# A perceiver block on one core: expert outputs turned through HBM, the first batch's projections started behind the experts, the four combinations in a row

## The chip, the cores and the metric

One core of a Trainium2 chip runs the whole program. Five engines run side by side, each with its own instruction queue: TensorE (PE, with its weight loads as PEld), VectorE (DVE), ScalarE (ACT), GpSimd (POOL) and SyncE (SP, which issues all the DMAs here). They meet only at semaphores. The metric is the device time of one execution in microseconds (us); the kernel before has a median of 1178.94 us over three runs (1177.52 to 1180.02).

## What is computed

Two layers over x (8 batches x 64 tokens x 512 features, 512 rows in all) and a context of 8 x 1601 x 512. Every sub-layer reads the layer-normed x and adds its result to x:

```python
x = x + xattn0(norm(x), ctx)      # attention to the context
x = x + wkv_attention(norm(x))    # a scan over time
x = x + experts(norm(x))          # the stage that the change rebuilds
x = x + xattn1(norm(x), ctx)      # 16 heads, 1601 keys a batch: most of the time
x = x + window_attention(norm(x))
x = x + int8_linear(norm(x))
# experts: 32 groups of 16 tokens, 64 experts of inner width 64
logits = grouped @ controller + tie
perm   = (logits == max over the 16 tokens of the group)
sel    = the token that each expert takes from each group
inner  = relu(sel @ f1 + bias)             # per expert: 32 groups x 512 -> 64
inter  = inner @ f2                        # per expert: 32 groups x 64 -> 512
out    = inter put back to its token by perm ("the combination")
```

## The kernel before, in words

Each engine has one block with its instructions in program order; the text numbers lines as the profile does. Rows are kept as four tiles of 128 tokens (`tt` 0 to 3).

**Experts.** `inner` (L1084) multiplies, for each pair of experts and four blocks of features, a weight of 128 rows x 64 columns from `f1s` with 64 columns of `sel`: those of both experts of the pair, so half of every product is thrown away. VectorE adds the bias to the wanted halves, and relu follows (L1470, L1475); the unwanted halves of `inner` are zeroed once (L1462). `inter` (L1097) multiplies slices of `f2s` with `inner`, which gives features x (expert, group); 16 banks are copied out by VectorE and ScalarE alternately (`evacuate`, L444). The result lies the wrong way round for the combination, so 64 transposes (`intert`, L415) turn it, and 16 more banks are copied out as `intern` (rows: experts).

**Combination and norm.** `combination(tt)` (L1113) makes the bank `y3` of tile tt with four products. VectorE adds it to `X`, takes the statistics, ScalarE the square root (L832), VectorE the normed rows (L1393 to L813); TensorE transposes them (`norm_transposes`), ScalarE writes the high part (L846), VectorE the low part (`norm_low`, L854). `normed` interleaves these four tiles one by one; `running` (L873) puts multiplications without use into the waits.

**Queries and the first batch.** fp32 products of the second cross attention are made of three fp32r passes over high and low parts (`three_passes`, L431, 12 matmuls a bank). `q4` (four banks) needs all normed tiles and the split of `wq4` by GpSimd (L710, L712). Then the steps of `FIRST4` run on every engine: `k` jobs (keys of chunk c, feature block), `v` jobs (values of a tile of 128 keys), `h` (split of the next chunk into high and low). They use a ring of three banks in `SB` (`BK`, `RING4`). After them `BATCH4` runs for batches 0 to 6, each with the projections of the next batch between its attention steps, and `LAST4` for the last batch and the two sub-layers that follow.

**Banks and order.** The middle stages share four PSUM banks in the order of the list `JOBS`; a job waits until the job four places earlier has been read. SP issues its DMAs in program order: `f2s` early, `Wk4` and `Wv4` behind `inner`, `Wq4` and the row `bp` behind `inter`, the first chunks of the context behind `intert` (L638 to L646).

Of the kernel before, what the change touches and what calls it, by code (L numbers as in the profile page):

```python
# [6 lines left out]
ALU = mybir.AluOpType  # L7
ACT = mybir.ActivationFunctionType
AX = mybir.AxisListType
F32 = mybir.dt.float32  # L10
# [15 lines left out]
EP = E // 2  # L26
G = B * T // NE
# [138 lines left out]
FIRST4 = [("h", 0), ("q", 0)] + EARLY4 + [("g", 0)]  # L166
BATCH4 = [attention(LATE4 + EARLY4, begins=b == 0, ahead=b < B - 2) for b in range(B - 1)]
CONTROL4 = "sohgq-mbpzelRNrEUA0C"
# [79 lines left out]

def mid_jobs():
# [32 lines left out]
    add("intert", 16, "da")  # L282
# [11 lines left out]
def build(nc, x, ctx_, ctx_end, W0, vecs, Wk, Wv, Wr, Wo, ctrl, f1, f2, Wq4, Wk4, Wv4,  # L294
# [7 lines left out]
    with ExitStack() as es:  # L302
# [40 lines left out]
        tiecol = sb("tiecol", [E, 1])  # L343
# [5 lines left out]
        minus_round = sb("minus_round", [P, 1])  # L349

        SC = psum("SC", [P, 2048])
        SB = psum("SB", [P, 2048])
        BK = [SB[:, k * 512:(k + 1) * 512] for k in range(4)]

# [97 lines left out]
        def spread_choice(eng, tt, name):  # L452

            inc(eng.tensor_tensor(permb[:, tt, :, :], permn[:, tt, :].unsqueeze(2).to_broadcast([P, E, 8]),
                                  gmask[:, :].unsqueeze(1).to_broadcast([P, E, 8]), ALU.mult), name)

# [13 lines left out]
        def by_batch(v):  # L470
# [15 lines left out]
        inner = Z[:, 1, :].rearrange("p (a k) -> p a k", k=2 * G)  # L486
        sel = R3.rearrange("p a c n -> p (a c n)").rearrange("p (c e g) -> p c e g", c=NC, g=G)
        intert = view(24576, 8192, NC, G, E)
        intern = view(16384, 8192, G // 2, D)

# [5 lines left out]
        batch4 = KW + VALS  # L496
        keys = [view(u * batch4, KW, HP, HK) for u in range(2)]
        vals = [view(u * batch4 + KW, VALS, KT_N, D) for u in range(2)]
        free4 = 2 * batch4

        low = [R[:, free4 + k * 2048:free4 + (k + 1) * 2048] for k in range(2)]
        wraw = R3[:, 0], R3[:, 2]

        low_r = [float32r(f"low{k}", free4 + k * 2048) for k in range(2)]
        high_r = [float32r("high0", free4 + 4096), float32r("high1", LT_AT)]
        wlow = [float32r(f"wlow{w}", R3_AT + 2 * w * 2048).rearrange("p (c n) -> p c n", n=D) for w in range(2)]
        whigh = [float32r(f"whigh{w}", R3_AT + (2 * w + 1) * 2048).rearrange("p (c n) -> p c n", n=D) for w in range(2)]
        wq4 = view(14336, 2048, NC, D)
        wp4 = view(0, 2048, NC, D)

        wq4_low, wq4_high, norm3_low = (cols(float32r(*a)) for a in (("wq4_low", 14336), ("wq4_high", 0),
                                                                    ("norm3_low", 2048)))
        norm_high = cols(high_r[1])
# [21 lines left out]
        short_keys = view(free4 + 6144, HP * MR, HP, MR)  # L535

        short_words = view(free4 + 6144, HP * MR + T)
        sums_inv = view(free4 + 6144 + HP * MR + T, NC * T)
# [13 lines left out]
        dt = [view(a, 2048, NC, D) for a in (2048, 4096, 6144, 8192)]  # L552
        normed4 = view(10752, 3 * D, 3, D)
        on5 = view(12288, 512, 2, 256)
        v5 = R[:, free4:free4 + 4096].rearrange("p (b j n) -> p b j n", j=HP // 2, n=P)
        k5 = view(free4 + 4096, 2048, NC, B * T)
# [10 lines left out]
        wq8 = view(10240, 512).bitcast(mybir.dt.int8).rearrange("p (c n) -> p c n", n=D)  # L567
        wq32 = view(10240, 512).bitcast(mybir.dt.int32).rearrange("p (c n) -> p c n", n=D // 4)
        wqt = view(12800, 1024).bitcast(BF16).rearrange("p (c n) -> p c n", n=D)
        xqt = view(13824, 1024).bitcast(BF16).rearrange("p (c n) -> p c n", n=D)  # L570
        xq = view(14848, 2048, NT, D)
        y6 = view(16896, 2048, NT, D)
        wsrow = view(18944, 512)
        bqrow = view(19456, 512)
# [370 lines left out]
        def steps4(eng, run):  # L945

            run(FIRST4, None, None)
            for b in range(B - 1):
                run(BATCH4[b], b, b % 2)
# [882 lines left out]
```

## Time and profile before

| | |
|---|---|
| median of the runs | 1178.94 us (1177.52 to 1180.02) |
| the profiled execution | 1176.5 us |
| its span, first to last instruction | 1174.7 us |
| TensorE busy | 1133.5 us (96%) |
| share of the chain that ended last on TensorE | 88% |
| mean granted TensorE clock | 0.994 |

The rows below come from this one execution; their times are microseconds from the start of its span. A row of the timeline gives start, length, engine, line, operation and shapes; lengths of matmuls overlap, so the pace of a group is its length divided by its count. A row of a table by stretches gives, for each engine, its busy time and its count of instructions, then the granted clock (1.00 is 2.4 GHz, 0.50 is 1.2 GHz), the share of the DMA engines and their GB/s.

### The profile page before, as it was taken

How to read it: one execution, taken by the hardware profiler on the slowest of the kernel's cores; microseconds unless marked ns; L12 is line 12 of the kernel's file. 1: busy time of each engine (PE TensorE's matmuls, PEld its weight loads, DVE VectorE, ACT ScalarE, POOL GpSimd, SP SyncE). 2: the span in 40 equal slices, each digit the busy share in tenths (PEclk: the TensorE clock that was granted, in tenths of full speed). 3: DMA queues.
4: the chain of work that ended last, by engine and by line, in shares of the span. 5: the costliest groups of instructions: out<-in, count | busy, mean ns of one | idle time of the engine just before them, and what ended most of it. 6: DMA issues, size and time to landing. Idle time of an engine off the chain costs nothing.

```text
span 1174.7 us, 35100 instructions
## 1 busy us (share of the span) xinstructions
PE 1133.5 (96%) x16122; PEld 854.5 (73%) x16122; DVE 619.1 (53%) x977; ACT 432.8 (37%) x824; POOL 333.6 (28%) x364
## 2 busy tenths in 40 slices
PE   8988999999899999999999999999999999999896
PEld 5433454488688789788788888888888878856573
DVE  2011259555412655655655655655655565486667
ACT  1010153124333434443533534433533543435343
POOL 0000000025000242533344333424434342364512
PEclk9899999999999999999999999999999999999999
DMA  9999981254001101101100200200111110320000
GB/s 369 363 415 409 394 324 60 87 202 165 26 18 59 38 20 60 38 20 60 38 21 25 74 21 25 74 20 25 45 41 34 38 38 20 132 83 2 21 1 37
DMA packets 27620, 115.75 MB, mean 99 GB/s; under 512 B 2504, under 2 KB 3016, under 8 KB 22352
## 3 DMA queue, kind: packets, MB, share of 16 engines
q1 hardware_dynamic: 27472, 113.50, 26.1%
q8 instruction: 127, 2.08, 0.7%
q14 instruction: 21, 0.17, 0.0%
HBM read 112.44 MB, written 1.05 MB: 97 GB/s over the span
## 4 chain that ended last, share of the span: by engine, by line
PE 88%; DVE 5%; DMA 4%; issue 2%; ACT 1%; POOL 0%; SPq 0%; DVEq 0%; ACTq 0%; POOLq 0%
PE SB L431 50%; PE SB L422 7%; PE SC L1211 6%; PE SB L1240 4%; DMA R<-in_ctx_t 3%; PE SB L1276 2%; PE SC L996 2%; PE SC L1020 2%; PE SB L1084 1%; PE SB L1097 1%; PE SC L1203 1%; PE SB L1259 1%; PE SB L415 1%; PE SC L873 1%; PE SC L1220 1%
## 5 line engine op out<-in xcount | busy, mean ns | idle before, releaser
L1723 ACT COPY R<-SB 64x512 f32<-64x512 f32 (+1 forms) x224 | 116.3, 519 | 190.9 <-PE SB L431 189.0
L431 PE MATMUL SB<-high,whigh 128*128 128x512 f32 (+2 forms) x512 | 180.4, 352 | 1.0 <-ACT Z L444 1.0
L1526 DVE TENSOR_REDUCE LN<-SC 128x64 f32<-128x768 f32 x128 | 116.6, 952 | 119.8 <-PE SC L1211 119.7
L431 PE MATMUL SB<-high,wlow 128*128 128x512 f32 (+2 forms) x512 | 178.5, 349 | 0.0
L431 PE MATMUL SB<-low,whigh 128*128 128x512 f32 (+2 forms) x512 | 177.1, 346 | 0.0
L431 PE MATMUL SB<-wlow,high 128*128 128x512 f32 (+1 forms) x416 | 165.5, 398 | 0.0
L431 PE MATMUL SB<-whigh,high 128*128 128x512 f32 (+1 forms) x416 | 164.2, 395 | 0.0
L431 PE MATMUL SB<-whigh,low 128*128 128x512 f32 (+1 forms) x416 | 164.0, 394 | 0.0
L745 POOL TENSOR_TENSOR added<-LN 128x768 f32<-128x768 f32 x32 | 58.7, 1834 | 249.8 <-ACT LN L1755 249.8
L745 POOL TENSOR_TENSOR added<-Z 128x768 f32<-128x768 f32 x32 | 58.6, 1831 | 243.2 <-ACT Z L1755 243.2
L431 PEld LDWEIGHTS SB<-high,whigh 128*128 128x128 f32 x512 | 97.0, 189 | 13.6 <-issue 1.4
L431 PEld LDWEIGHTS SB<-high,wlow 128*128 128x128 f32 x512 | 97.0, 190 | 11.0
L431 PEld LDWEIGHTS SB<-low,whigh 128*128 128x128 f32 x512 | 96.8, 189 | 10.0
L1750 ACT COPY LN<-SC 128x128 f32<-128x128 f32 x64 | 17.0, 265 | 216.2 <-PE SC L1220 215.9
L1501 DVE COPY R<-SB 128x512 f32<-128x512 f32 (+1 forms) x104 | 71.1, 685 | 47.1 <-PE SB L431 46.1
L431 PEld LDWEIGHTS SB<-wlow,high 128*128 128x128 f32 (+1 forms) x416 | 76.8, 185 | 17.9
L431 PEld LDWEIGHTS SB<-whigh,low 128*128 128x128 f32 (+1 forms) x416 | 76.5, 184 | 18.0
L431 PEld LDWEIGHTS SB<-whigh,high 128*128 128x128 f32 (+1 forms) x416 | 76.8, 185 | 16.8
L1211 PE MATMUL SC<-qb,R 32*64 32x64 f32 x6144 | 87.1, 232 | 0.0
L1541 DVE TENSOR_TENSOR LN<-SC,LN 128x768 f32<-128x768 f32 x64 | 58.3, 952 | 50.1 <-ACT LN L1750 50.1
L1541 DVE TENSOR_TENSOR Z<-SC,LN 128x768 f32<-128x768 f32 x64 | 58.2, 950 | 42.8 <-ACT LN L1750 42.8
L1211 PEld LDWEIGHTS SC<-qb,R 32*64 32x64 f32 x6144 | 78.3, 130 | 0.0
(235 smaller groups left out, 1843.1 us busy)
## 6 DMA issues: line engine op xcount, KB each, us to landing
R<-in_ctx_t SPq DMA_DIRECT2D x32, 1024.0 KB, 6.0
R<-in_ctx SPq DMA_DIRECT2D x8, 3072.0 KB
R<-in_ctx_t SPq DMA_DIRECT2D x16, 644.0 KB, 7.0
R<-in_f SPq DMA_DIRECT2D x4, 2048.0 KB, 15.1
R<-in_f SPq DMA_DIRECT2D x1, 8192.0 KB, 25.0
R<-in_ctx_t SPq DMA_DIRECT2D x12, 512.0 KB, 3.6
R<-in_Wk SPq DMA_DIRECT2D x3, 1024.0 KB, 10.3
R<-in_Wv SPq DMA_DIRECT2D x3, 1024.0 KB, 8.8
```

Of the source, the lines that this page charges most:

```text
L422: last = pe.matmul(bk[:, :], lhs(k), rhs(k), start=k == 0, stop=k == NC - 1)
L431: last = pe.matmul(out_, lhs[a][:, k, :], rhs[b][:, k, :], start=n == 0, stop=n == 3 * NC - 1)
L745: inc(pool.tensor_tensor(added[:, :], p4_flat[w][0], p4_flat[w][1], ALU.add), "added4")
L996: last = pe.matmul(banks[w * T:(w + 1) * T, at + a:at + e], gt[:, k, p * P + w * T:p * P + (w + 1) * T], piece(slots[c][w], c)[:, k, a:e], ...
L1020: last = pe.matmul(banks[w * T:(w + 1) * T, out1_at], pt1[0:n, t, w * T:(w + 1) * T], cn[u][w][0:n, t, :], start=t == 0, stop=t == KT_N - 1)
L1211: last = pe.matmul(sc_half[g][64 * j:64 * j + 64, r, a * T:(a + 1) * T], keys[u][rows, x, a * P + 64 * j:a * P + 64 * j + 64], qb[rows, x, ...
L1240: last = pe.matmul(BK[3][j * HD:(j + 1) * HD, pairs * T:(pairs + 1) * T], vals[side][0:m, t, h * HD:(h + 1) * HD], probabilities, start=t ...
L1276: last = pe.matmul(bk[:, 0:at_.stop - at_.start], weight[:, k, ec * P:(ec + 1) * P], LT[:, k, at_], start=k == 0, stop=k == NC - 1)
L1501: inc(dve.tensor_copy(dst, src(BK[n])), f"read4_{n}")
L1526: inc(dve.tensor_reduce(tops[:, r * T:(r + 1) * T], sc_head[:, :, r, 0:6 * T].rearrange("p g (a q) -> p q g a", q=T), AX.XY, ALU.max), "ha ...
L1541: inc(dve.tensor_tensor(p4_half[x % 2][g], sc_half[g][:, :, 0:6 * T].rearrange("p r (a q) -> p r a q", q=T), top.unsqueeze(2).to_broadcast ...
L1723: last = act.copy(keys[nu][64 * half:64 * half + 64, pairs, first * P:first * P + full], src[:, :, 0:full])
```

## The change

Its parts, in the order of the program:

1. `inner` multiplies each expert with its own 32 columns only (`place_of` gives the expert's place in `sel`; the host permutes the controller's columns, and the tie becomes a row that `tensor_tensor` adds). The zeroing of `inner` is gone, bias and relu work on 32 columns an expert.
2. `inter` is formed the other way round: `inner` (64 rows x 32 groups) is the weight, `f2` (512 columns) streams. 64 products in eight rounds `m` of eight fill two banks a round, four experts to each 64-row half. 16 banks are copied out as before.
3. The 64 transposes and their 16 copies are gone. Each round is written to HBM (`scratch`, 8 DMAs of 512 KB); when all have landed, 32 DMAs of 64 partitions x 2 KB bring it back as `intern` with experts as rows. `Wq4` and `bp` are issued behind these.
4. The first chunk of the context, `Wk4` and `Wv4` are loaded behind the banks 0, 1, 2 of `inner`; their splits move: chunk 0 to ScalarE and VectorE inside `inner`, `Wk4` to ScalarE and GpSimd, `Wv4` to GpSimd.
5. `FIRST4` begins with the four `k` jobs of chunk 0 and three `v` jobs, on banks of `SC`; then come the four combinations in a row, the fourth `v` job, the four transposes, `q4`, and the rest as before. All multiplications without use from `inner` on are gone.
6. `three_passes` runs pass by pass over the four blocks, not block by block. Buffers in `R` have new places.

```diff
-FIRST4 = [("h", 0), ("q", 0)] + EARLY4 + [("g", 0)]
+FIRST4 = K0 + [("v", 0), ("v", 1), ("v", 2), ("c", 0), ("c", 1), ("c", 2), ("c", 3), ("v", 3), ("t", 0), ("t", 1),
+               ("t", 2), ("t", 3), ("h", 1), ("q", 0)] + REST4 + [("g", 0)]
...
-                k, (a, b) = n // 3, ((0, 0), (0, 1), (1, 0))[n % 3]
+                k, (a, b) = n % NC, ((0, 0), (1, 0), (0, 1))[n // NC]
...
+            sp.wait_ge(*filled("inner", 0))
+            load_chunk(0, 0)
+            sp.wait_ge(*filled("inner", 1))
+            inc(sp.dma_start(wraw[0], natural(Wk4)), "wk4_in", 16)
+            sp.wait_ge(*filled("inner", 2))
+            inc(sp.dma_start(wraw[1], natural(Wv4)), "wv4_in", 16)
+            for m in range(EM):
+                for r in range(2):
+                    sp.wait_ge(*readout("inter", 2 * m + r))
+                inc(sp.dma_start(scratch[:, m], inter[:, m]), "scratch_first" if m < 2 else "scratch_out", 16)
+            sp.wait_ge(sem("scratch_first"), 16 * 2)
+            sp.wait_ge(sem("scratch_out"), 16 * (EM - 2))
+            rows = scratch.rearrange("(j a r) m s d -> r (m s) j a d", j=4, r=2)
+            for a in range(G // 2):
+                for r in range(2):
+                    inc(sp.dma_start(intern[64 * r:64 * r + 64, a, :], rows[r, :, :, a]), f"intern_in{a // 4}", 16)
+            inc(sp.dma_start(wq4, natural(Wq4)), "wq4_in", 16)
...
-                            last = pe.matmul(bk[64 * r:64 * r + 64, j * 64:(j + 1) * 64],
+                            last = pe.matmul(bk[64 * r:64 * r + 64, j * G:(j + 1) * G],
                                              f1s[q][:, k, j * P + 64 * r:j * P + 64 * r + 64],
-                                             sel[:, k, 2 * (8 * q + j):2 * (8 * q + j) + 2, :],
+                                             sel[:, k, place_of(8 * q + j, r), :], start=k == 0, stop=k == NC - 1)
...
+            for m in range(EM):
+                if m % 2 == 0:
+                    pe.wait_ge(*readout("inner", m // 2))
+                bks = [open_bank(pe, "inter", 2 * m + r) for r in range(2)]
+                for j in range(4):
+                    for r in range(2):
+                        last = pe.matmul(bks[r][32 * j:32 * j + 32, :], inner[64 * r:64 * r + 64, 4 * m + j, :],
+                                         f2s[64 * r:64 * r + 64, 4 * m + j, :], start=True, stop=True)
...
             def combination(tt):
-                for i in range(4):
-                    pe.wait_ge(*readout("intert", 4 * tt + i))
+                pe.wait_ge(sem(f"intern_in{tt}"), 16 * 8)
...
-            normed(pe, 3, combination, (1.8, 1.2, 0.5, 1.8))
...
             for q in range(4):
+                if q == 3:
+                    dve.wait_ge(sem("high"), 1)
+                    low_part(dve, cols(low_r[0]), cols(low[0]), cols(high_r[0]), "split_first")
```

## Rows read from the trace of the kernel before

**Rows 1.** The page: the span, and the chain that ended last by engine.
```profile
span 1174.7 us, 35100 instructions
PE 88%; DVE 5%; DMA 4%; issue 2%; ACT 1%; POOL 0%; SPq 0%; DVEq 0%; ACTq 0%; POOLq 0%
```
**Rows 2.** Busy time by stretches: us, each engine (instructions), clock, DMA share, GB/s.
```profile
247.80:263.40 15.60, 15.30 (x512) 15.12 (x512) 5.58 (x10) 0.00 (x0) 0.00 (x0) 1.00 0.17 59
263.40:281.00 17.60, 17.39 (x533) 17.11 (x530) 6.80 (x11) 7.71 (x10) 5.23 (x2) 1.00 0.35 123
281.00:288.70 7.70, 7.46 (x68) 7.16 (x66) 5.14 (x8) 4.48 (x8) 6.52 (x3) 1.00 0.50 172
288.70:304.60 15.90, 12.97 (x103) 8.75 (x103) 12.73 (x30) 4.49 (x10) 3.90 (x2) 1.00 0.35 133
304.60:316.80 12.20, 11.17 (x49) 8.94 (x49) 5.55 (x8) 2.20 (x4) 0.00 (x0) 1.00 0.00 0
316.80:338.60 21.80, 21.80 (x96) 18.05 (x97) 4.18 (x4) 7.88 (x13) 0.00 (x0) 1.00 0.00 1
```
**Rows 3.** The chain that ended last, 240 to 345 us: start, length, what.
```profile
303.55 0.70 DVE norm_low L854
304.25 0.35 issue
304.61 11.18 PE SB L431 x48
...
316.80 28.39 PE SB L431 x124
```
**Rows 4.** Timeline of TensorE: small matmuls of four shapes, with their counts.
```profile
41.81 3.71 PE L976 MATMUL SB<-vcols,Z 128*128 128x1 f32 x32
234.26 2.27 PE L873 MATMUL SC<-ident 128*128 128x128 f32 x18
288.73 1.92 PE L1113 MATMUL SB<-R,Z 128*32 128x512 f32 x16
401.55 1.25 PE L1211 MATMUL SC<-qb,R 32*64 32x64 f32 x92
```
**Rows 5.** Copies out of PSUM by VectorE and ScalarE, 235 to 305 us, by form.
```profile
L444 DVE COPY R<-SB 128x512 f32<-128x512 f32 x16 | 11.1, 691 | 13.2 <-PE SB L1097 10.2 <-PE SB L415 3.0
L444 ACT COPY R<-SB 128x512 f32<-128x512 f32 x16 | 9.4, 586 | 29.2 <-PE SB L1097 25.8 <-PE SB L415 3.4
```
**Rows 6.** DMA issues: KB each, median us from issue to landing (Wq: 222 to 300 us).
```profile
R<-in_f SPq DMA_DIRECT2D x1, 8192.0 KB, 25.0
out<-X SPq DMA_DIRECT2D x4, 256.0 KB, 2.0
R<-in_Wq SPq DMA_DIRECT2D x1, 1024.0 KB, 5.1
```
**Rows 7.** Timeline of SP's queue: four issues in a row, at two places.
```profile
0.80 1.81 SPq L587 DMA_DIRECT2D X<-in_x  x4
158.33 4.39 SPq L631 DMA_DIRECT2D R<-in_f  x4
```
**Rows 8.** Timeline of VectorE in the norm behind the combinations.
```profile
289.87 0.69 DVE L1393 TENSOR_TENSOR X<-X,SB 128x512 f32<-128x512 f32 x1 [0.77 <-PE SB L1113]
292.68 0.67 DVE L1393 TENSOR_TENSOR X<-X,SB 128x512 f32<-128x512 f32 x1
295.42 0.68 DVE L854 TENSOR_TENSOR norm_low<-SB,high 128x512 fp32r<-128x512 f32 x1
```
**Rows 9.** Timeline of GpSimd: the split of the query weight.
```profile
285.95 1.89 POOL L710 CAST wq_high<-R 128x2048 fp32r<-128x2048 f32 x1 [1.10 <-DMA R<-in_Wq]
287.93 4.55 POOL L712 TENSOR_TENSOR wq_low<-R,wq_high 128x2048 fp32r<-128x2048 f32 x1
```
**Rows 10.** Busy time and granted clock behind L976 and behind a DMA wait.
```profile
44.00:45.00 1.00, 1.00 (x11) 1.00 (x11) 0.00 (x0) 0.00 (x0) 0.00 (x0) 1.00 0.97 418
46.00:47.00 1.00, 1.00 (x4) 0.42 (x6) 0.00 (x0) 0.00 (x0) 0.00 (x0) 0.50 0.97 418
51.00:52.00 1.00, 1.00 (x5) 0.30 (x3) 0.00 (x0) 0.00 (x0) 0.00 (x0) 0.50 0.71 257
117.00:118.00 1.00, 0.45 (x2) 0.33 (x4) 0.00 (x0) 0.00 (x0) 0.00 (x0) 0.50 1.00 418
121.00:122.00 1.00, 1.00 (x8) 0.31 (x4) 0.00 (x0) 0.00 (x0) 0.00 (x0) 1.00 1.00 403
1166.00:1168.00 2.00, 0.24 (x2) 0.06 (x1) 1.93 (x5) 0.72 (x1) 0.51 (x2) 1.00 0.00 0
```

More of the change, by code:

```diff
@@ L26 @@
 EP = E // 2
+EM = E // 8
 G = B * T // NE
@@ L455, in spread_choice, with low_part @@
                                   gmask[:, :].unsqueeze(1).to_broadcast([P, E, 8]), ALU.mult), name)
+        def low_part(eng, low_, raw, high, name):
+            for c in range(NC):
+                last = eng.tensor_tensor(low_[:, c, :], raw[:, c, :], high[:, c, :].bitcast(F32), ALU.subtract)
+            inc(last, name)
         def b4(bk):
@@ L658, in load_batch @@
             def load_batch(b):
-                for c in range(KC):
+                for c in range(b == 0, KC):
                     if c >= 2:
@@ L1101, in _ @@
[L1101 to L1105 removed]
+            for m in range(EM):
[6 more added lines that the diff above has]
+                                         f2s[64 * r:64 * r + 64, 4 * m + j, :], start=True, stop=True)
+                        if j == 3:
+                            last.then_inc(filled("inter", 2 * m + r)[0], 1)
@@ L1510, in run4 @@
                 for kind, x in steps:
-                    if kind == "v":
+                    if kind == "c":
+                        norm(dve, 3, add_row("y3"), tiles=range(x, x + 1))
+                    elif kind == "t":
+                        norm_low(dve, 3, x, norm3_low)
+                    elif kind == "v":
                         n = tile_keys(x)
@@ L1518, in run4 @@
                         split_low(x)
+                        if steps is FIRST4 and x == KC - 1:
+                            dve.wait_ge(sem("bp_in"), 16)
+                            for tt in range(NT):
+                                inc(dve.tensor_tensor(X[:, tt, :], X[:, tt, :], bprow, ALU.add), "xbp")
                     elif kind == "l":
@@ L1694, in _ @@
             sel_out(act, "a", act.copy)
-            for w, name in enumerate(("wk4_in", "wv4_in")):
-                evacuate(act, "a", "inter", inter_dst, range(8 * w, 8 + 4 * w))
-                act.wait_ge(sem(name), 16)
-                inc(act.copy(whigh[w], wraw[w]), "whigh")
-            evacuate(act, "a", "inter", inter_dst, range(12, 16))
-            evacuate(act, "a", "intert", lambda gp: (intern[:, gp, :], bank("intert", gp)[:, :]))
-            norm_act(act, 3)
+            act.wait_ge(sem("chunk_in0"), 16)
+            inc(act.copy(high_r[0], low[0]), "high")
+            act.wait_ge(*filled("inner", 1))
+            act.wait_ge(sem("wk4_in"), 16)
+            for c in range(NC):
+                inc(act.copy(whigh[0][:, c, :], wraw[0][:, c, :]), "whigh")
+            evacuate(act, "a", "inter", inter_dst)
             def run4(steps, b, u):
@@ L1746, in run4 @@
                     elif kind == "k":
+                        if steps is FIRST4 and (kind, x) == K0[2]:
+                            act.wait_ge(sem("scratch_first"), 16 * 2)
                         keys_out(*x)
```

226 lines of the change are left out of this document (111 added, 115 removed).

## The prediction, on record before the changed kernel was run

> **What bounds the kernel now.** I read the page first: TensorE holds 88% of the chain that ended last [rows 1], so a change pays only where it takes TensorE's work or waits off that chain. Then I cut the stretch around the change into stages [rows 2]. From the end of `inner` at 263.4 us to 338.6 us, where the first batch's chunk 0 is projected, there are 75.2 us: `inter` and its filler 17.6, transposes 7.7, combinations and norm 15.9, `q4` 12.2, eight `k` and `v` jobs 21.8. Two kinds of time show. In 281.0 to 288.7 TensorE only turns data. In 288.7 to 304.6 it is called busy for 13.0 us, but most of that is filler: VectorE is busy 12.7 of 15.9, and its last `norm_low` releases `q4` [rows 3]. So the norm is a VectorE chain with TensorE idle in substance, while 21.8 us of TensorE work that needs nothing from it stands behind it. After 316.8 the projections run without a gap [rows 3]. The change takes the turning off TensorE and puts 19 us of that work ahead of the norm, as cover for a round trip through HBM.
>
> **`inner`.** Its 512 records take 15.6 us [rows 2], 30.5 ns each or 61 ns for each of two column tiles. The moving side shrinks from 64 to 32 columns; the weights keep 64. Whether this pays is shown by two other shapes [rows 4]: 128x128 weights with 1 moving column run at 3.71/32 = 116 ns, with 128 moving columns at 2.27/18 = 126 ns. A 128th of the moving columns gained 8% or less, so the weight load sets the pace when the moving side is not longer than the weight is wide. Bounds: no gain, or half (7.1 us, if only the moving columns count). I take none, the end the rows are next to. The Trainium skill ("TensorE: Matmul & The Clock Gate", LDWEIGHTS) says that a load costs columns divided by 1.2 ns whatever the rows: 53 ns for 64 columns, against 61 measured. By it `inner` also stays near 14 to 15.6 us. `inner`'s zeroing and the shorter bias operations are off the path.
>
> **`inter`.** 64 products, 128 records of 512 columns. Four 128x32 tiles at once are shown by the combinations: 16 records in 1.92 us [rows 4], 0.9 us for two records on each of four tiles. A round of the new `inter` is two records on each of eight 64x32 tiles. Eight tiles at a time are shown only with short streams: 92 records in 1.25 us, 13.6 ns each [rows 4], beyond what four tiles would allow. So a round costs between 0.9 us (eight at once) and 1.8 (four). I take 0.95 and 7.8 us in all with the copies: VectorE takes 0.69 and ScalarE 0.59 a bank, side by side, one bank each a round [rows 5]. Upper bound 14.4. End: 263.4 + 7.8 = 271.2, where before the turned result was complete only at 288.7. The removed wait for bias and relu needs no filler: rounds 0 to 5 use banks of `inner` that are finished.
>
> **Cover.** Four `k` and three `v` jobs: 7 x 12 matmuls at 21.80/96 = 0.227 us [rows 2] = 19.1 us, to 290.3. Their operands: chunk 0, `Wk4`, `Wv4` are issued at about 251.9, 255.8 and 259.7 (quarters of `inner`) and each lands in 5.1 us [rows 6]; ScalarE's and GpSimd's splits, 1.9 and 4.6 us per weight as for `Wq4` [rows 9], give the keys' low part at about 267 and the values' at 275, against needs at 271.2 and 282. VectorE's split of chunk 0 stands ahead of `inner`'s last bias; it fits in the 3.9 us before that bank is full. Cost nothing; if a load is 4 us late, the keys wait for that time.
>
> **The round trip.** The first round's copy is done near 265, SP writes from about 265.4 on. 4 MB at the rate of `f2s` (8 MB in 25.0 us [rows 6]) is 12.5 us: all landed at 277.9. The only write in the trace, 256 KB in 2.0 us [rows 6], would give 32 us if the writes did not overlap; I take 12.5, because eight DMAs queue as the load's packets do. Then 32 loads: SP issues four small ones in 1.81 us [rows 7], 0.45 each, so 14.5 us, the last at 292.4 and landed 2 us later; one of larger size took 1.1 each (4.39 for four [rows 7]), upper bound 35 us. SP waits here with `Wq4`, `bp` and chunk 1 queued behind it. The first eight loads have landed by 283.6, before the first combination at 290.3. Against the halves speaks the Trainium skill ("DMA: Bandwidth & Descriptors", Rules for kernel authors): transfers to two partition halves serialize, and one of 128 partitions is better. By that rule of the Trainium skill half of the 14.5 us is wasted; the sum has all 32 in line already.
>
> **Combinations to `q4`.** From the first combination to VectorE's add are 1.14 us (288.73 [rows 4] to 289.87 [rows 8]). A tile without `norm_low` takes from 292.68 to 295.42 plus its tail, 2.83 us [rows 8]; four make 11.3. Then come the fourth value's copy (0.69), two `norm_low` of 0.69, and now a bank wait: transpose 2 needs the bank of transpose 0, which that first `norm_low` frees only after all four norms. Transpose 0.66, ScalarE 0.57, two more `norm_low`: 17.0 us in all against 15.9 before, ending at 307.3. The fourth combination waits for the bank of the second until 294.9 and for its loads until about 294.4: both under the norm of tile 0 to 2. The fourth `v` job lies there too.
>
> `Wq4` is the near tie: issued at 292.8, landed 297.9 [rows 6], split by GpSimd in 6.5 us as one piece [rows 9], somewhat more in eight pieces: 304.4 to 307. I take `q4` at 307.8. TensorE works about half of the time from 291 to 308 and the filler is gone. A pure wait of 3.9 us cost the clock for about 4 us (0.50 at 117 to 118, 1.00 at 121 to 122), while a stretch with 0.24 of 2 us busy kept it [rows 10]. Between nothing and 2 us lost; I take 0.9.
>
> `q4` 11.2 [rows 3]: 307.8 + 11.2 + 0.9 = 319.9, and the rest of `FIRST4` starts there. Chunk 1 lands near 303, its split ends by 311. Before it started at 338.6. **Sum: 18.7 us won.** The pass order and new places in `R` are costed at nothing: the paces of all three passes are alike in the trace (0.227 us with the same weight or another). From 319.9 on the jobs, banks and chunk loads follow as before, TensorE bound.
>
> 1176.5 (the profiled execution; 1174.7 of span and 1.8 around) - 18.7 = 1157.8. The median lies 2.4 us above that execution, so **1160 us**.
>
> **Rivals.**
> 1. *The round trip or `Wq4` ends last by several us.* The slack is about 1 us; from then on every us counts. With writes halfway between the bounds (22 us) `q4` moves by 9: 1169. For it: no row shows a long write. Against: the load of `f2s` moved 335 GB/s with its start and end in the time [rows 6]. 0.20.
> 2. *Slower: SP's queue.* If each half costs the 1.1 us of [rows 7] (35 us instead of 14.5) and the writes run at 21 us, `q4` starts 28 us late: 1188. It decides from 19 us of excess on, 46 us for the trip instead of 27. By the Trainium skill ("DMA: Bandwidth & Descriptors", Anatomy of one DMA) a DMA has a fixed 2 us; in series that would be an estimated 64 us and more for the 32, and the time 1210. Against: the four loads at 0.80 are issued 0.45 apart. 0.07.
> 3. *TensorE takes longer in the experts.* `inter` at four tiles: 6.6 us more, 1167. Or the clock: 3.7 us of matmuls with one moving column were followed by a clock of 0.50 for over 5 us, though TensorE was busy throughout [rows 10]; if 32 columns on 64 wide weights do the same after the first quarter of `inner`, 11 us more, 1171. 0.12.
> 4. *`inner` halves:* 7 us earlier, everything behind it too: 1153. 0.08.
> 5. *No change:* the early jobs don't start because an operand is late by their whole length; nothing in the rows points there. 0.02, 1179.
>
> **How the numbers follow.** The forecast has 0.51, its own bounds 1156 to 1165. The range takes in rival 4 and rivals 1 and 3 for the most part: 1152 to 1171. Faster by over 0.2% (2.4 us, about what a measurement of this kernel can tell) is the forecast, rivals 3, 4 and nearly all of 1: 0.90; within 0.2%: rival 5 and a tail, 0.03; slower: 0.07.
>
> **What would show it.** Right: 512 records of `inner` still in 14 to 16 us; `inter` near 8; the projections following it without a gap; the first combination released by TensorE's own order and not by a DMA; `q4` released by `norm_low` or by GpSimd near 308; the rest of `FIRST4` at about 320; from there on the same spacing as before. Wrong: a TensorE wait on `intern`, writes landing after 285, SP's issues over 0.6 us apart, a granted clock of 0.50 in `inner`, or a longer period in the batches, which would mean that the pass order or the new places matter.

## The result, and the profile after

The changed kernel takes 1174.81 us (median of 12 executions, 1173.23 to 1178.38), the kernel before, measured beside it, 1178.59 (1177.07 to 1181.07). The ratio is 0.9969, with a 95% interval of 0.9959 to 0.998: faster by 3.8 us, where 18.7 were forecast. The time lies above the range given (1152 to 1171). The profiled execution took 1177.08 us with a span of 1174.7.

The page of the changed kernel, its span and the chain that ended last by engine, answers to [rows 1]:
```profile
span 1174.7 us, 34108 instructions
PE 86%; DMA 5%; DVE 4%; issue 2%; SPq 2%; POOL 1%; ACT 0%; DVEq 0%; ACTq 0%; POOLq 0%
```
TensorE has 2 points less of the chain, and SP's queue (SPq) has appeared with 2%. The table of stretches, which answers to [rows 2], shows where (columns: window, length, busy time of TensorE, its weight load, VectorE, ScalarE and GpSimd with instruction counts, granted clock, DMA share, GB/s):
```profile
247.41:255.74 8.33, 8.33 (x276) 8.22 (x276) 1.23 (x4) 0.00 (x0) 0.00 (x0) 1.00 0.66 231
255.74:257.74 2.00, 0.00 (x2) 0.00 (x1) 0.21 (x1) 1.61 (x1) 0.00 (x0) 0.87 0.57 173
257.74:270.54 12.80, 12.80 (x244) 12.74 (x250) 4.78 (x6) 2.47 (x5) 5.00 (x4) 0.50 0.42 139
270.54:280.27 9.73, 9.44 (x130) 2.10 (x129) 5.88 (x10) 4.28 (x8) 7.34 (x8) 0.81 0.61 240
280.27:299.40 19.13, 19.13 (x84) 15.66 (x84) 1.94 (x4) 5.07 (x9) 0.00 (x0) 1.00 0.66 217
299.40:321.39 21.99, 12.08 (x62) 6.12 (x61) 13.52 (x30) 4.53 (x9) 7.51 (x9) 0.77 0.68 220
321.39:334.14 12.75, 12.75 (x49) 10.39 (x50) 3.68 (x3) 0.82 (x2) 0.00 (x0) 0.87 0.01 1
```
The first three rows are `inner`. Its first 276 records run at 30.2 ns, as before. Then TensorE does nothing for 2.00 us, and the other 236 records take 12.80 us, 54 ns each, at a granted clock of 0.50 (1.2 GHz). The fall lies inside the stop, whose own clock is 0.87. So `inner` takes 23.1 us instead of 15.6. Row four is `inter`, row five the seven early `k` and `v` jobs, row six the combinations and the norm, row seven `q4`.

The chain that ended last in the changed kernel, which answers to [rows 3] (start, length, what), shows what stands ahead of `q4`:
```profile
247.41 8.33 PE SB L1130 x275
255.74 2.00 issue
257.74 12.80 PE SB L1130 x236
270.54 9.49 PE SB L1141 x127
280.06 0.70 DVE R L457
280.78 6.29 DMA inter_rows<-R
287.13 0.57 SPq L678
...
307.50 5.90 DMA R<-in_Wq
...
313.45 2.48 POOL wq_high L745 x4
...
316.01 4.98 POOL wq_low L749 x4
```
The chain doesn't pass through the early jobs at all: it goes from `inter` through the writes, SP's 32 load issues, the transfer of `Wq4` and GpSimd's split of it. TensorE's own rows in that stretch (timeline; in brackets the idle time ahead and who ended it) tell the same:
```profile
299.50 1.92 PE L1151 MATMUL SB<-R,Z 128*32 128x512 f32 x16
304.44 1.44 PE L1151 MATMUL SB<-R,Z 128*32 128x512 f32 x8 [3.02 <-DMA R<-inter_rows]
309.48 1.93 PE L1151 MATMUL SB<-R,Z 128*32 128x512 f32 x8 [3.60 <-DMA R<-inter_rows]
321.39 1.46 PE L444 MATMUL SB<-norm_high,wq_high 128*128 128x512 f32 x4 [2.24 <-POOL wq_low L749]
```
The third and fourth combination wait for the loads, and `q4` for the split.

The forecast against the trace, in us of the span:

| | before | forecast | after | late by, in this step |
|---|---|---|---|---|
| end of `inner` | 263.4 | 263.4 | 270.5 | 7.1 |
| early `k` and `v` jobs start | – | 271.2 | 280.3 | 1.9 |
| their end | – | 290.3 | 299.4 | 0.0 |
| `q4` starts | 304.6 | 307.8 | 321.4 | 4.5 |
| rest of `FIRST4` starts (before: as much done) | 338.6 | 319.9 | 334.1 | 0.7 |

Of 18.7 us, 14.2 are lost by then and 4.5 are left. `inner` itself started 0.4 us earlier in this execution (247.41 against 247.81), which the table counts in the change's favour. The first score product of the batches starts at 375.75 us, before at 380.47 (4.72 earlier), the last at 1091.95, before at 1095.75 (3.80 earlier).

### The profile page after: what moved, and what is told of

The parts are those of the page before. It is cut to its first block, busy times and chain, and to the rows that moved or that the text cites. A ratio compares the mean times of both kernels' runs of the same rounds, so it can differ in the third digit from the quotient of the medians.

```text
span 1174.7 us, 34108 instructions
## 1 busy us (share of the span) xinstructions
PE 1124.3 (96%) x15602; PEld 835.0 (71%) x15602; DVE 612.2 (52%) x967; ACT 427.4 (36%) x818; POOL 338.3 (29%) x380
## 4 chain that ended last, share of the span: by engine, by line
PE 86%; DMA 5%; DVE 4%; issue 2%; SPq 2%; POOL 1%; ACT 0%; DVEq 0%; ACTq 0%; POOLq 0%
PE SB L444 45%; PE SB L435 7%; PE SC L1254 6%; PE SB L1283 4%; DMA R<-in_ctx_t 3%; PE SC L444 3%; PE SB L1319 2%; PE SC L1043 2%; PE SC L1067 2%; PE SB L1130 2%; SPq L678 2%; PE SC L1246 1%; PE SB L1302 1%; PE SB L1327 1%; PE SC L1263 1%
## 5 line engine op out<-in xcount | busy, mean ns | idle before, releaser
L1763 ACT COPY R<-SB 64x512 f32<-64x512 f32 (+1 forms) x196 | 101.9, 520 | 149.4 <-PE SB L444 147.7
L792 POOL TENSOR_TENSOR added<-LN 128x768 f32<-128x768 f32 x32 | 58.8, 1838 | 251.3 <-ACT LN L1801 251.3
L444 PE MATMUL SB<-whigh,low 128*128 128x512 f32 (+1 forms) x376 | 106.2, 397 | 0.0
L444 PE MATMUL SB<-high,whigh 128*128 128x512 f32 (+2 forms) x448 | 106.0, 352 | 0.0
L444 PE MATMUL SB<-wlow,high 128*128 128x512 f32 (+1 forms) x376 | 105.9, 397 | 0.0
L444 PE MATMUL SB<-whigh,high 128*128 128x512 f32 (+1 forms) x376 | 105.9, 397 | 0.0
L444 PE MATMUL SB<-high,wlow 128*128 128x512 f32 (+2 forms) x448 | 104.6, 349 | 0.0
L444 PE MATMUL SB<-low,whigh 128*128 128x512 f32 (+2 forms) x448 | 103.9, 348 | 0.0
L444 PEld LDWEIGHTS SB<-high,whigh 128*128 128x128 f32 x448 | 75.7, 189 | 12.0
L444 PEld LDWEIGHTS SB<-high,wlow 128*128 128x128 f32 x448 | 75.7, 191 | 8.4
L444 PEld LDWEIGHTS SB<-low,whigh 128*128 128x128 f32 x448 | 74.4, 189 | 9.5
L444 PEld LDWEIGHTS SB<-wlow,high 128*128 128x128 f32 (+1 forms) x376 | 68.1, 184 | 16.4
```

The lines of the kernel that those rows point to most:

```text
L792: inc(pool.tensor_tensor(added[:, :], p4_flat[w][0], p4_flat[w][1], ALU.add), "added4")
L1763: last = act.copy(keys[nu][64 * half:64 * half + 64, pairs, first * P:first * P + full], src[:, :, 0:full])
```

## The experiments

Times after `inner`'s start are used below, since that start moves by up to 2.7 us from one execution to another (246.19 to 248.88). In the changed kernel `q4` starts 73.98 us after it, by the forecast 60.0. All versions but the repeat and the last one were executed once, and executions of the changed kernel lie up to 5 us apart (1173.23 to 1178.38), so the stages of the traces are compared and not the totals.

**What takes `inner`'s clock.** Theory: two things together, a stop of TensorE that the early loads cause, and the 32 moving columns of the stream around it. Rival: the narrow stream alone, as rival 3 had it.

First, the three loads issued only when `inner` is complete, with their splits behind the copies of `inter`:
```diff
-            sp.wait_ge(*filled("inner", 0))
+            sp.wait_ge(*filled("inner", 3))
             load_chunk(0, 0)
-            sp.wait_ge(*filled("inner", 1))
             inc(sp.dma_start(wraw[0], natural(Wk4)), "wk4_in", 16)
-            sp.wait_ge(*filled("inner", 2))
```


> The changed kernel with chunk 0, Wk4 and Wv4 issued only when all of inner is filled (their splits moved behind the copies of inter on ScalarE and VectorE), so that no data DMA of the program runs during inner. Theory A, the loads hold up TensorE's instruction stream: the 2.0 us gap inside inner is gone, the granted clock stays 1.00 and inner takes 15.5 to 16 us instead of 23. Theory B, 32 moving columns on 64 wide weights do not hold the clock: the clock falls to 0.50 within inner all the same and inner takes over 20 us. By both the first keys start 8 to 12 us after inter, so the time of the whole is no better than that of the changed kernel.

Measured: 1176.76 us. Timeline of TensorE, the late loads, and below it the stretch of `inner`:
```profile
248.42 4.51 PE L1128 MATMUL SB<-R 128*64 128x32 f32 x148 [0.31 <-ACT R L967]
253.43 11.35 PE L1128 MATMUL SB<-R 128*64 128x32 f32 x364 [0.51 <-issue]
264.71 8.03 PE L1139 MATMUL SB<-R,Z 64*32 64x512 f32 x128
282.16 1.22 PE L444 MATMUL SC<-high,whigh 128*128 128x512 f32 x2 [9.42 <-POOL wlow L770]
```
```profile
248.42:264.78 16.36, 15.69 (x520) 15.34 (x527) 2.15 (x6) 0.00 (x0) 0.00 (x0) 1.00 0.16 56
```
`inner` 16.4 us, no stop behind record 276, clock 1.00 in all of it; `inter` 8.0 us. So 32 moving columns alone don't bring the clock down (nor does the stop of 0.51 us behind record 148), and the loads do cause the long stop. The splits that moved with them don't: in the changed kernel ScalarE hasn't begun one when TensorE stops (0.00 in the first row of `inner` above), and VectorE's comes later still, at 265.0. The keys pay for it: they start 9.4 us later than TensorE could.

Second, the same loads as in the changed kernel, but 64 moving columns again (half of the products go unused; VectorE's bias takes the wanted halves, which is not shown):
```diff
-                            last = pe.matmul(bk[64 * r:64 * r + 64, j * G:(j + 1) * G],
+                            first_ = place_of(8 * q + j, 0)
+                            last = pe.matmul(bk[64 * r:64 * r + 64, j * 2 * G:(j + 1) * 2 * G],
...
-                                             sel[:, k, place_of(8 * q + j, r), :], start=k == 0, stop=k == NC - 1)
+                                             sel[:, k, first_:first_ + 5:4, :], start=k == 0, stop=k == NC - 1)
```


> The changed kernel with 64 moving columns in inner again (both experts of a pair, half of the product unused) and the loads where the change put them. Theory A, loads and gap alone bring the clock down: gap of about 2 us and a clock of 0.50 behind it as in the changed kernel, inner 22 to 24 us. Theory B, the narrow stream is what does not hold or restore it: with or without the gap the clock stays at 1.00 or is back within 4 us, inner takes 16 to 20 us, and q4 starts 4 to 7 us earlier than in the changed kernel (321.4).

Measured: 1173.84 us. Timeline of TensorE with 64 columns, the two stretches of `inner` around the end of the stop, and VectorE's low part of chunk 0 in the same kernel:
```profile
251.13 3.95 PE L1131 MATMUL SB<-R 128*64 128x64 f32 x128 [0.17 <-issue]
257.06 3.94 PE L1131 MATMUL SB<-R 128*64 128x64 f32 x127 [1.97 <-issue]
262.15 3.37 PE L1131 MATMUL SB<-R 128*64 128x64 f32 x109 [1.15 <-issue]
269.88 8.70 PE L1142 MATMUL SB<-R,Z 64*32 64x512 f32 x112 [3.33 <-DVE Z L1520]
```
```profile
246.42:257.06 10.64, 8.49 (x277) 8.24 (x277) 2.28 (x6) 1.87 (x1) 0.00 (x0) 1.00 0.65 205
257.06:265.52 8.46, 7.31 (x244) 7.11 (x251) 4.98 (x5) 2.20 (x5) 4.53 (x4) 1.00 0.65 224
```
```profile
262.34 6.16 DVE L473 TENSOR_TENSOR low<-R,high 128x512 fp32r<-128x512 f32 x4
```
The stop of 1.97 us is there, and the clock stays at 1.00 through it and to the end of `inner`. It takes the stop and the narrow stream together. Over all the profiled executions it is the same: in seven with 32 columns and a stop of 1.18 to 2.00 us the rest of `inner` ran at 0.50 or 0.51, in four with 64 columns and stops of up to 1.97 us all of it at 1.00. In the kernel before, the matmuls with one moving column that rival 3 points to were followed by a stop too, of 0.45 us, with the clock at 1.00 ahead of it and at 0.50 behind it [rows 10]:
```profile
45.98 7.51 PE L996 MATMUL SC<-R,LT 128*64 128x512 f32 x20 [0.45 <-DVE exb L444]
```
A second loss shows here: VectorE's four low parts took 6.16 us beside GpSimd's split, and the last bias of `inner` stood behind them, so that `inter` waited 3.33 us. The 4.0 us that `inner` gained (19.1 against 23.1) were mostly given back there: `q4` starts 72.90 us after `inner`'s start, 1.1 earlier and not the expected 4 to 7.

Third, with the turned write (below), only chunk 0 during `inner`, `Wk4` and `Wv4` behind it, and ScalarE's split of `Wk4` behind its copies of `inter`:
```diff
             load_chunk(0, 0)
-            sp.wait_ge(*filled("inner", 1))
+            sp.wait_ge(*filled("inner", 3))
             inc(sp.dma_start(wraw[0], natural(Wk4)), "wk4_in", 16)
-            sp.wait_ge(*filled("inner", 2))
```


> The kernel with the turned write (16 writes of 64 partitions, 4 loads), and in it only chunk 0 is loaded during inner; Wk4 and Wv4 are issued when inner is complete, and ScalarE's splitting of Wk4 stands behind its copies of inter. Theory A (TensorE's instructions come as packets of 16 KB through the same 16 DMA engines, one for each 128 records of inner; the packet due during chunk 0's transfer comes late, TensorE runs dry for 2 us, and after that the narrow stream doesn't bring the clock back): the gap stays after 276 records, 1.7 to 2.0 us, the clock falls to 0.50, inner takes 21 to 23 us as before. Theory B (it takes the second load, Wk4, queued behind the first at the same moment): no gap, clock 1.00 throughout, inner 16.0 to 16.8 us. In both the first keys start about 17.4 us after inner's end as in the kernel with all three loads behind inner, so by A about 8 us later than in the changed kernel and by B 1 to 2 us later. Time by A 1177 to 1180, by B 1170 to 1172.

Measured: 1180.51 us, with the keys 15.9 us behind `inner`'s end. Table of stretches, chunk 0 alone:
```profile
247.01:256.31 9.30, 8.43 (x276) 8.23 (x276) 1.22 (x4) 0.39 (x1) 0.00 (x0) 1.00 0.62 215
256.31:257.49 1.18, 0.01 (x1) 0.00 (x1) 0.21 (x1) 1.18 (x1) 0.00 (x0) 0.97 0.00 0
257.49:270.29 12.80, 12.80 (x244) 12.74 (x250) 3.13 (x6) 0.33 (x1) 0.00 (x0) 0.50 0.01 3
```
One load is enough; a stop of 1.18 us is too. It falls at the same record. The clock then stays at 0.50 with DMA idle (0.01), so it isn't traffic that holds it down.

Why record 276 = 148 + 128? The DMA view has a queue of kind "instruction". In the stretch of 5.9 us behind its packet at 251.1 us the kernel with late loads has the next packet of 16 KB; in the like stretch behind the one at 249.3 the changed kernel has none, while chunk 0 is in transfer (first the late loads, 251.3 to 257.2, then the changed kernel, 249.5 to 255.4; columns: packets, MB, share of 16 engines):
```profile
q8 instruction: 1, 0.02, 0.9%
q1 hardware_dynamic: 8, 0.01, 0.6%
```
```profile
q1 hardware_dynamic: 186, 1.13, 56.5%
```
Read in steps of 0.2 us, the packets start 4.0 us apart with late loads (251.1, 255.1, 259.1), which is the 128 records' own pace of 3.9. In the changed kernel the second comes 6.2 us behind the first (249.3, 255.5), 2.2 late: the stop is 2.00. With chunk 0 alone 5.4 (249.9, 255.3), 1.4 late: 1.18. So the packets are read as TensorE's instructions: they come through the same DMA engines as the data, and a stream of 30 ns records has too little in hand when a transfer stands ahead of them. Their number fits as well: 127 packets on this queue before and 122 after, while TensorE's matmuls and weight loads, 256 to a packet, make 126.0 and 121.9. That the loads bring the stop about is shown by the late loads; that they do it by way of these packets is argued from times and counts, since no row names the engine that a packet is for. The Trainium skill ("Runtime: NRT & Kernel Launch", Instruction fetch mechanics) has the blocks of 16 KB and 256 instructions, as here 128 weight loads and 128 matmuls; it calls their cost mostly hidden, and these rows show 1.2 to 2.0 us that are not.

**The round trip.** Theory: SP's 32 issues and `Wq4` behind them make `q4` late. First `Wq4` ahead of the 32 loads:
```diff
+            inc(sp.dma_start(wq4, natural(Wq4)), "wq4_in", 16)
             for a in range(G // 2):
...
-            inc(sp.dma_start(wq4, natural(Wq4)), "wq4_in", 16)
```


> The changed kernel with the load of Wq4 issued ahead of the 32 loads of intern instead of behind them. Theory: q4 is late only because Wq4 stands behind 32 issues of 0.64 us. Then Wq4 is split by 302 and q4 starts when the norm chain lets it, at 315 to 317 instead of 321.4, 4 to 6 us won. Rival: the last of the 32 loads and the norm chain behind the fourth combination are as late as Wq4, and q4 starts within 1.5 us of 321.4.

Measured: 1175.19 us; `q4` 74.27 us after `inner`'s start, no gain. `Wq4` was split by 302, but the last load landed at 311.64, the fourth combination started at 311.69, and now VectorE's `norm_low` released `q4`. The order doesn't matter while the 32 issues take 20.3 us.

Then the rows turned in the write: 16 writes, each of every second partition, and four loads of 128 partitions with 8 KB in each in place of 32:
```diff
-                inc(sp.dma_start(scratch[:, m], inter[:, m]), "scratch_first" if m < 2 else "scratch_out", 16)
+                for r in range(2):
+                    inc(sp.dma_start(scratch[r, m].rearrange("s j a d -> (j a) s d"), inter[r:P:2, m]),
+                        "scratch_first" if m < 2 else "scratch_out", 16)
...
-            for a in range(G // 2):
-                for r in range(2):
-                    inc(sp.dma_start(intern[64 * r:64 * r + 64, a, :], rows[r, :, :, a]), f"intern_in{a // 4}", 16)
+            for tt in range(NT):
+                inc(sp.dma_start(intern[:, 4 * tt:4 * tt + 4, :], rows[:, 4 * tt:4 * tt + 4]), f"intern_in{tt}", 16)
```


> The changed kernel with the turn done on the write: 16 writes of 64 partitions (256 KB each) into an HBM tensor that already has the order of intern, and 4 loads of 128 partitions x 8 KB (1 MB each) instead of 32 of 128 KB; Wq4 stays behind the loads. Theory, SP's price per DMA: the loads are issued in 2 to 3 us instead of 20.3, the last combination no longer waits for a DMA, Wq4 is issued near 290 and q4 starts at 308 to 313 (8 to 13 us earlier). Rival, the rate through HBM (205 GB/s were seen during the 32 loads): 4 MB still take 20 us, intern and Wq4 land where they did, and q4 starts within 3 us of 321.4.

And the same with 32 loads again, each on 128 partitions with 1 KB (the changed kernel: 64 with 2 KB); the cut is against the version with four loads:
```diff
-            for tt in range(NT):
-                inc(sp.dma_start(intern[:, 4 * tt:4 * tt + 4, :], rows[:, 4 * tt:4 * tt + 4]), f"intern_in{tt}", 16)
+            for a in range(G // 2):
+                for h in range(2):
+                    inc(sp.dma_start(intern[:, a, 256 * h:256 * h + 256], rows[:, a, 256 * h:256 * h + 256]),
+                        f"intern_in{a // 4}", 16)
```


> The kernel with the turned write, in which the result comes back in 32 loads again, but each on all 128 partitions with 1 KB in each (the changed kernel: 64 partitions with 2 KB in each; both 128 KB). Theory A (SP's price for one load sets the pace): 0.5 to 0.64 us apart, 16 to 20.3 us for the 32, about 200 to 260 GB/s; Wq4 issued 14 to 18 us later than in the kernel with 4 loads, q4 73 to 75 us after inner's start, time 1173 to 1176. Theory B (the halves of 64 partitions set it, since each feeds only half of the ways): 10 to 11 us at 390 to 420 GB/s, q4 69.5 to 71 after inner's start, 1170 to 1172.

Measured: 1170.75 and 1171.84 us. SP's queue (start, length of the group of issues, count) in the changed kernel, then with four loads, then with 32 of 128 partitions:
```profile
273.24 8.45 SPq L672 DMA_DIRECT2D inter_rows<-R  x8
287.13 20.33 SPq L678 DMA_DIRECT2D R<-inter_rows  x32
```
```profile
273.94 12.47 SPq L673 DMA_DIRECT2D inter_rows<-R  x16
288.97 2.05 SPq L679 DMA_DIRECT2D R<-inter_rows  x4
```
```profile
289.15 15.05 SPq L680 DMA_DIRECT2D R<-inter_rows  x32
```
A load is issued in 0.64 us in the first, 0.51 in the second, 0.47 in the third. With four loads every combination runs without a wait for data, `norm_low` releases `q4`, and it starts 69.45 us after `inner`'s start, 4.5 earlier: the whole loss of this step, though less than the 8 to 13 expected. With 32 full loads it starts at 71.94. Neither price alone explains the 20.3 us: the count costs most of it (15.05 for 32 against 2.05 for four), the halves the other 5.3 (the order of the rows in HBM changed with them; that wasn't tried by itself). The Trainium skill's rule on halves, cited in the prediction ("DMA: Bandwidth & Descriptors", Rules for kernel authors), held in direction: 0.17 us a load, not half.

**What the batches gave back.** Theory: the pass order or the new places cost 0.9 us from the first to the last score product (716.20 us against 715.28). The old pass order everywhere:
```diff
-                k, (a, b) = n % NC, ((0, 0), (1, 0), (0, 1))[n // NC]
+                k, (a, b) = n // 3, ((0, 0), (0, 1), (1, 0))[n % 3]
```


> The changed kernel with one edit: the three passes of a product run in the old order again (high by high, high by low, low by high for each of the four contraction tiles), everywhere. In the changed kernel's trace the first score product of each head starts 4.72 us before the old kernel's at the first head of the first batch and only 3.80 us before it at the last head of the last: 0.11 to 0.13 us are given back in each batch. If the pass order is the cause, the distance from the first to the last of these starts is the old kernel's again, 715.28 us, against 716.20 in the changed kernel, and about 0.9 us are won in all; if the new places in SBUF are the cause, the distance stays at 716.1 to 716.3. The front is as in the changed kernel to within 0.5 us: 2 us gap in inner, clock 0.50 behind it, inner 23 us; the first keys need the low part 1.5 us earlier than with the new order, which is ready anyway. Time 1173 to 1176.

Measured: 1177.29 us, distance 716.78, no shorter than with the new order. Nothing speaks for the order as the cause. The changed kernel itself once more:

> The changed kernel itself once more. If the 0.9 us that the batches gave back belong to the kernel (its places or its order), the distance from the first to the last score product is 716.2 us again; if they belong to one execution, it is 715.0 to 715.5 as in four of its relatives. The clock at the product with Wo, 0.57 in its first trace and 1.00 in some relatives, may come out either way. Inner 23 us with a gap of 1.7 to 2.0 us, 32 loads in 20.3 us, q4 73.5 to 74.5 us after inner's start. Median 1173 to 1176.

Measured: 1175.22 us (6 executions), ratio 0.9971, 95% interval 0.996 to 0.9982. The distance is 715.32 this time: the 0.9 us belong to an execution and not to the kernel. The end differs as well. The product with `Wo` at about 1100 us took 3.60 us before, 5.85 in the first trace of the changed kernel and 4.75 in the second, by the clock (the stretch 1096 to 1104 of before, of after, and of after once more):
```profile
1096.00:1104.00 8.00, 6.71 (x158) 4.25 (x141) 7.44 (x13) 2.62 (x5) 6.17 (x7) 1.00 0.01 2
```
```profile
1096.00:1104.00 8.00, 6.81 (x22) 3.52 (x21) 6.37 (x12) 3.14 (x6) 5.61 (x8) 0.57 0.00 1
```
```profile
1096.00:1104.00 8.00, 6.73 (x34) 3.55 (x36) 6.29 (x12) 3.38 (x7) 5.78 (x8) 0.79 0.00 1
```
Ahead of it lies another stop. The last score product runs in one piece before; in the changed kernel TensorE stops behind 86 of its 92 records, for 1.39 us, with no data transfer under way (the end of the score product before, then after):
```profile
1095.89 1.26 PE L1211 MATMUL SC<-qb,R 32*64 32x64 f32 x92
```
```profile
1094.63 0.34 PE L1254 MATMUL SC<-qb,R 32*64 32x64 f32 x6 [1.39 <-issue]
```
Three of the traces lack this stop (before, and the two versions with spare products below), and in them `Wo` takes 3.60 us; in the ten with it, of 0.98 to 1.56 us, `Wo` takes 3.60 to 5.85. The stop and the slower product are 3.6 us together, nearly all of the 3.80 by which the last score product starts earlier, and the two profiled spans are equal at 1174.7. When such a stop costs the clock and when not wasn't tried.

**Both losses mended.** The turned write, 64 moving columns, and VectorE's low part ahead of `inner`'s third bias instead of its fourth:
```diff
-                if q == 3:
+                if q == 2:
                     dve.wait_ge(sem("high"), 1)
```


> The kernel with the turned write and with inner's moving side at 64 columns again (half of the products are not used), and VectorE's low part of chunk 0 stands ahead of inner's third bias and not its fourth. By the theory that the 2 us gap and the narrow stream together bring the clock down, and that the low part behind GpSimd's splitting held inter back in the earlier wide run: the gap of 2 us stays, clock 1.00 in all of inner, 17.5 us from inner's start to its end; low part from 257.1 to 260.6, under inner's third bank; inter follows at once, 8.0 to 9.0 us; first keys 26 to 27 us after inner's start (33.0 in the kernel with the turned write alone), q4 62 to 63 us after it (69.45), time 1163 to 1165. If the low part holds up inner's third bias and by it inter, 2 to 3 us more. Against the theory: clock 0.50 in inner with 64 columns too, q4 at 68 to 70, 1170.

Measured: 1165.44 us; `inner` 18.7 us at clock 1.00 with stops of 0.43, 1.42 and 1.15, first keys 28.1 and `q4` 64.93 us after `inner`'s start (62 to 63 expected). The low part now takes 2.50 us, since GpSimd isn't at work beside it (6.16 above). The clock theory held; `inner` was 1.2 us longer than expected because of the third stop, and `inter` 9.1 us because it still waits 0.49 us for the bias.

On top of it, spare products of 128 columns between the transposes of the norm, where TensorE waits for VectorE, and the old pass order in the batches alone:
```diff
                         norm_transposes(pe, 3, x)
+                        if x % 2:
+                            free = bank4(REST4[0])
+                            for _ in range(15 if x == 1 else 6):
+                                pe.matmul(free[:, 0:P], ident[:, :], ident[:, :], start=True, stop=True)
```


> The kernel with the turned write, inner at 64 columns and the low part ahead of inner's third bias, and two edits more that lie in other stretches. First, TensorE runs 15 spare products of 128 columns behind the second and 6 behind the fourth transpose of the norm, where it otherwise waits for VectorE: if the wait is what takes the clock to 0.50 in q4, q4 runs at 1.00 and takes 11.2 us in place of 13.7, 2.5 us earlier from then on; if the fillers get in the way of the transposes, q4 starts up to 1 us later. Second, the old pass order in the batches alone (the first batch's projections and q4 keep the new one): the distance from the first to the last score product is 715.3 us if the order is the cause of the loss there and 716.2 if not. Time 1160 to 1162 with both, 1163 to 1165 with neither.

Measured: 1160.03 us. The norm's end and `q4`, with four loads and no spare products, then with them:
```profile
309.80:317.42 7.62, 1.97 (x10) 1.61 (x9) 5.39 (x11) 3.54 (x6) 2.29 (x3) 0.68 0.26 89
317.42:331.10 13.68, 13.68 (x49) 11.06 (x50) 3.67 (x3) 1.30 (x2) 0.00 (x0) 0.80 0.00 0
```
```profile
303.40:310.77 7.37, 5.92 (x53) 5.60 (x51) 5.76 (x12) 3.55 (x6) 2.76 (x3) 1.00 0.28 102
310.77:321.74 10.97, 10.97 (x49) 9.09 (x50) 3.67 (x3) 1.18 (x2) 0.00 (x0) 1.00 0.00 0
```
`q4` took 13.68 us with four loads and 12.44 in the version that this one is built on (clock 0.80 and 0.88); with the spare products it takes 10.97 at 1.00, and it starts no later, 63.93 us after `inner`'s start. The distance in the batches was 715.89, between the two values expected, so it tells nothing of the pass order, as the repeat above explains. The last version has the changed kernel's own pass order everywhere:

> The turned write, inner at 64 columns, the low part of chunk 0 ahead of inner's third bias, the spare products between the transposes of the norm, and the changed kernel's own pass order everywhere. If the four causes found so far (the clock in inner, SP's 32 issues with Wq4 behind them, the low part next to GpSimd's splitting, the clock in q4) are the loss, the time is the forecast's: q4 starts 63 to 65 us after inner's start and takes 11.0 to 11.3 us, first to last score product 715.0 to 715.8 us, median 1158 to 1162. If the look at the sister kernel (1160.03) was a lucky one, 1163 to 1166.

Measured: 1160.15 us (median of 5, 1159.56 to 1162.57), ratio to the kernel before 0.9843, 95% interval 0.9829 to 0.9856. `q4` starts 64.64 us after `inner`'s start and takes 11.1; the first score product starts at 363.60, 16.9 us earlier than before, or 15.3 counted from `inner`'s start. In the profiled execution (1162.57, the longest of the five) the batches took 718.32, outside what was expected: the clock was 0.83 at 1009 to 1019 us. So the change, with these mends, gives about what was forecast for it without them: 18.8 us between the medians, by the forecast 18.7. That the two are so near is luck in part, since the trace places 15.3 us in the stages that the forecast was about.

## Why the prediction was wrong, point by point

- **`inner` at 15.6 us: the step that failed.** The pace was right: 30.2 ns a record with half the moving columns, so halving gained nothing, as the prediction took it (rival 4 fell; half of 15.6 us would be 7.8, where the prediction has 7.1). The Trainium skill's price of a weight load, cited there, agrees: 60 ns for a record on each of two column tiles, against its 53. What it didn't price is the three loads, put among the records. It asked whether the operands would be there in time, but not what their transfers do to TensorE: a stop of 2.00 us and a clock of 0.50 behind it, 7.1 us at the end of `inner`. The clock's fall stood among the rivals (rival 3, 11 us from the first quarter on). It came behind 276 of the 512 records, and by another cause: not the short stream by itself, which kept 1.00 with late loads, but the stream with a stop in it. Behind L976 TensorE wasn't busy throughout either: a stop of 0.45 us lay there, just ahead of the stretches that [rows 10] shows at 0.50.
- **`inter` at 7.8 us: right in kind.** Eight tiles at once run, 8.0 us at a full clock (late loads). In the changed kernel it took 9.5, starting at clock 0.50. "Rounds 0 to 5 use banks that are finished" was wrong: the second round takes banks 2 and 3 of `inter`, which are `inner`'s banks 2 and 3, so it waits for the last bias. It cost 0.4 to 0.8 us in the last three versions and 3.3 where the low part stood ahead.
- **Cover: right.** 19.13 us against 19.1, without a gap, all operands in time. With `inner` late the keys had 9 us more than planned. The operands would have been there without it: the keys' low part was done at 266.2 us, chunk 0's at 268.6 and the values' at 278.1, against the needs at 271.2 and 282 in the plan.
- **The round trip: a term mis-sized.** Writes: from first issue to landing 13.8 us against 12.5, near. Loads: 0.64 us each, not 0.45, since the row taken [rows 7] was of loads with 128 partitions; 20.3 us in place of 14.5. `Wq4` behind them was issued 14.7 us later than forecast (307.50 against 292.8), and `q4` followed 13.9 us behind that (forecast 15.0, by the norm): 13.6 late, 4.5 more than the 9.1 brought along. The prediction named 0.6 us as a sign; it bounded the price at 1.1 and still took the low end.
- **Rival 1** (the trip or `Wq4` ends last) therefore came true as well, with 4.5 us instead of 9, and by the price of the loads and not by long writes. Rival 2 fell: 0.64 us a load and not 1.1, writes 13.8 us and not 21. Nor did the loads cost 2 us each in series, as its sentence on the Trainium skill ("DMA: Bandwidth & Descriptors", Anatomy of one DMA) reckons; that section is about DMAs that GpSimd issues. On SP a load landed 2.7 us after its issue (median), but the issues were 0.64 us apart. Each rival was given its chance as the only one; the time for both together, 1160 + 7.1 + 1.9 + 4.5 + 0.7 = 1174.2, stood in no sentence, and the range ended at 1171.
- **Combinations to `q4` at 17.0 us: right** where loads don't interfere: 17.2 with four loads (300.22 to 317.42), 17.3 in the last version. **The clock loss of 0.9 us in `q4`** was 1.6 in the changed kernel (12.75 against 11.18 [rows 3]) and 2.5 with four loads, where TensorE idles longer.
- **Pass order and new places at nothing:** borne out to within what differs between executions. That the rest follows "as before" was not so at the end: the stop in the last score product and the slower `Wo`, 3.6 us in the profiled execution, stood in the forecast at nothing.
- **The range:** it was built from single failures, though two of them were independent and both had rows that spoke for them.

## What to carry to other kernels

When loads are moved under a stretch of short matmuls, price what they do to TensorE's own instruction stream: look at the DMA view's instruction packets and at the distance between them, and try to place the loads where records are long (untried here). A narrower moving side gained nothing here in a stretch that is bound by weight loads, and with the wider one the same stops left the clock at 1.00. Price a DMA issue from a row with the same partition count, and where several rivals are independent, let the range hold their sum.

## What the runs showed of the hardware

- A stop of 1.18 us ahead of 236 records with 32 moving columns left the granted clock at 0.50 for 12.8 us, although TensorE was busy throughout; with 64 columns stops of 1.15 to 1.97 us left it at 1.00.
- Issues on SP: 0.64 us for 64 partitions of 2 KB, 0.47 for 128 of 1 KB, 0.51 for 128 of 8 KB. The last two are near each other with eight times the bytes between them, but the price is no constant: four loads of 2 MB in the kernel before took 1.10 each [rows 7].
- TensorE stopped with no data transfer beside it too: for 1.39 us, behind 86 records of 13 ns each. That it lacked instructions there is a reading, not shown.
- VectorE's four low parts of 512 columns: 2.50 us alone, 3.56 with GpSimd's split beside them for part of the time, 6.16 with it beside them throughout. The Trainium skill ("SBUF — State Buffer", Who interferes with whom) has VectorE and GpSimd share one pair of ports when VectorE reads two operands from SBUF; these rows agree in direction.
- What the runs leave open: why a stop took the clock with 32 columns and not with 64, why `inner` stayed at 0.50 to its end, and whether a smaller load, between two instruction packets, would pass without a stop; none of it was tried.
